# The last K products ahead of the last Q products, and three softmax tiles finished in the Gram stage

**Profile.** One profiled execution on the slowest core, in us unless ns is written; L12 is line 12 of the kernel. 1 busy time (PEld: TensorE's weight loads), 2 busy tenths in 40 slices (PEclk: granted clock), 3 DMA queues, 4 the chain that ended last, 5 costly groups with the idle time before them and its releaser, 6 DMA issues. The chain is left out here.

```text
span 488.6 us, 7652 instructions
## 1 busy us (share of the span) xinstructions
PE 459.7 (94%) x2334; PEld 376.0 (77%) x2334; DVE 338.7 (69%) x600; ACT 232.8 (48%) x455; POOL 279.7 (57%) x324
## 2 busy tenths in 40 slices
PE   4988999998999997999999999999989999899997
PEld 2766788886867786888878878888777788788885
DVE  5779988887789625655665788888788642565553
ACT  5873333332677733555543243333456643455553
POOL 2466544446599512877773444444468960487783
PEclk9998999999999998999999999999999999899999
DMA  7701011101123410334341111110100000033333
GB/s 249 270 23 44 26 39 43 43 23 37 49 64 98 143 43 1 108 130 130 129 152 65 43 44 43 43 43 21 43 1 1 2 0 0 23 130 129 130 129 109
DMA packets 19396, 34.74 MB, mean 71 GB/s; under 512 B 2572, under 2 KB 2600, under 8 KB 19368
## 3 DMA queue, kind: packets, MB, share of 16 engines
q1 hardware_dynamic: 19352, 34.38, 21.4%
q10 hardware_dynamic: 16, 0.00, 0.0%
HBM read 25.99 MB, written 8.39 MB: 70 GB/s over the span
## 5 line engine op out<-in xcount | busy, mean ns | idle before, releaser
L658 ACT ACTIVATE z<-PS,filmB,filmA 128x128 f32<-128x128 f32 x128 | 48.8, 457 | 62.5 <-PE PS L1079 62.5
L361 POOL TENSOR_TENSOR exp_q<-exp_q,rq 128x512 f32<-128x512 f32 x28 | 29.5, 1052 | 72.1 <-DVE rq L741 72.1
L500 ACT ACTIVATE exp_q<-eq 128x512 f32<-128x512 f32 (+1 forms) x32 | 20.2, 633 | 77.5 <-PE PS L1079 57.4
L1073 PE MATMUL PS<-Wk_high,zT_high 128*128 128x512 f32 x128 | 54.5, 426 | 0.1
L396 POOL TENSOR_TENSOR z_low<-z,z_high 128x512 fp32r<-128x512 f32 x32 | 45.3, 1422 | 15.3 <-ACT z_high L576 15.2
L1073 PE MATMUL PS<-Wo_high,ek_high 128*128 128x512 f32 x128 | 53.8, 420 | 0.2 <-DVE ek_low L1042 0.2
L1073 PE MATMUL PS<-Wq_high,zT_high 128*128 128x512 f32 x128 | 52.7, 412 | 0.0
L1075 PE MATMUL PS<-Wk_high,zT_low 128*128 128x512 f32 x128 | 51.4, 402 | 0.0
L1074 PE MATMUL PS<-Wk_low,zT_high 128*128 128x512 f32 x128 | 51.1, 399 | 0.0
L1073 PE MATMUL PS<-ek_high,z_high 128*128 128x512 f32 x128 | 51.0, 399 | 0.0
L1075 PE MATMUL PS<-Wo_high,ek_low 128*128 128x512 f32 x128 | 50.8, 397 | 0.0
(11 more groups left out here) (137 smaller groups left out, 1064.2 us busy)
## 6 DMA issues: line engine op xcount, KB each, us to landing
xs<-in_x SPq DMA_DIRECT2D x62, 256.0 KB, 2.7
out<-z SPq DMA_DIRECT2D x32, 256.0 KB, 2.1
z<-in_L_cond_film_emb_W SPq DMA_DIRECT2D x16, 256.0 KB, 2.7
k<-in_L_cond_Wk SPq DMA_DIRECT2D x4, 256.0 KB, 4.8
k<-in_L_cond_Wq SPq DMA_DIRECT2D x4, 256.0 KB, 7.0
eq<-in_L_cond_Wv SPq DMA_DIRECT2D x1, 1024.0 KB, 7.8
eq<-in_L_cond_film_out_W SPq DMA_DIRECT2D x1, 1024.0 KB, 7.2
z<-in_x SPq DMA_DIRECT2D x2, 256.0 KB, 2.7
```

The costliest lines, as they stand in the source:

```text
L361: g.tensor_tensor(heads(es[:, :]), heads(es[:, :]), per_head(rq[:, u, :]), ALU.mult).then_inc(en_ready, 1)
L658: a.activation(s32[:, u, cols], PS[:, T_BANK[u], cols], ACT.Silu, bias=filmB[:, c, b:b + 1], scale=filmA[:, c, b:b + 1]).then_inc(silu_rea ...
L1073: nc.tensor.matmul(out_ps, lh, rh, start=start, stop=False)
```

**Old kernel.**

| | before |
|---|---|
| time, median of 3 (range) | 490.25 us (489.56 to 490.88) |
| profiled execution: its time, its span | 490.64 us, 488.6 us |
| TensorE (PE) matmul busy | 459.7 us, 94% |
| VectorE (DVE) busy | 338.7 us, 69% |
| ScalarE (ACT) busy | 232.8 us, 48% |
| GpSimd (POOL) busy | 279.7 us, 57% |
| TensorE, 113.9 to 128.0 us (end of the first stage, first batch) | busy 12.42 of 14.10 us |
| TensorE, 128.0 to 182.0 us (Gram stage, first batch) | busy 52.98 of 54.00 us |
| TensorE, 349.5 to 365.0 us (end of the first stage, second batch) | busy 13.81 of 15.50 us |
| TensorE, 365.0 to 415.0 us (Gram stage, second batch) | busy 46.63 of 50.00 us |

**Task.**

```python
xn = _layernorm(x, norm_scale, norm_bias)
q, k, v = xn @ Wq + bq, xn @ Wk + bk, xn @ Wv + bv
k = jnp.where(mask, -jnp.inf, k)
v = jnp.where(mask, 0.0, v)
...
q = jax.nn.softmax(q, axis=-1)      # over the 32 features of a head
k = jax.nn.softmax(k, axis=2)       # over the 2048 rows
attn = jnp.einsum('bhse,bhsd->bhed', k, v)
y = jnp.einsum('bhtd,bhed->bhte', q, attn)
...
scale, shift = jnp.split(jax.nn.silu(emb) @ film_emb_W + film_emb_b, 2, axis=-1)
h = _layernorm(y, ...) * (1.0 + scale[:, None, :]) + shift[:, None, :]
return x + jax.nn.silu(h) @ film_out_W + film_out_b
```

**Patch.** At the end of the first stage the order of TensorE's work is changed from k14, k15, q14, q15 to k13, k14, k15, q13, q14, q15. Nine products of q13 stand ahead of the first transpose of the maximum and three behind it, then tile 12's softmax transposes, three products of q14, the second transpose of the maximum, and the rest. Since q13 now comes late, the transposed z of tile 13 is written to the third ring slot of exp(k). Tiles 13, 14 and 15 (before: 14 and 15) have the softmax of q finished by VectorE and ScalarE in the Gram stage. Their transposes stand ahead of the Gram products of tiles 6 and 10 and, for tile 15, behind the second attention product. The FiLM units start one tile earlier.

```diff
+        def zT_at(i, u):
+            if isinstance(i, int) and i % TILES == TILES - 3:
+                return tuple(t[:, RING - 1, :].rearrange("p (c t) -> p c t", c=C) for t in (ek_h, ek_l))
+            return zT_h[:, u, :, :], zT_l[:, u, :, :]
...
-            if 3 <= i <= 8:
-                return [i - 3]
-            return [6 + 2 * (i - 9), 7 + 2 * (i - 9)] if 9 <= i <= 13 else []
+            if 2 <= i <= 9:
+                return [i - 2]
+            return [8 + 2 * (i - 10), 9 + 2 * (i - 10)] if 10 <= i <= 13 else []
...
@@ GpSimd, end of the first stage
-                q_norm(TILES - 3, 1)
+                rstd_x(TILES - 2, 0)
+                q_norm(TILES - 5, 1)
+                q_shift(TILES - 4, 0)
+                rstd_x(TILES - 1, 1)
+                q_norm(TILES - 4, 0)
...
@@ ScalarE, Gram stage
                     if i == 2:
+                        exp_q(TILES - 3, 1)
+                    if i == 7:
+                        eT_keep(TILES - 3, 1)
                         exp_q(TILES - 2, 0)
-                    if i == 6:
+                    if i == 11:
                         eT_keep(TILES - 2, 1)
                         exp_q(TILES - 1, 1)
-                    if i == 10:
-                        eT_keep(TILES - 1, 1)
...
                 for c in range(1, C):
                     gt_keep(c)
+                act.wait_ge(te_done, n0 + TILES)
+                a.activation(eq[:, TILES - 1, :], PS[:, 4, :], ACT.Copy).then_inc(te_kept, 1)
...
@@ VectorE, end of the first stage
-                with dve.Fori(2 if b == 0 else 1, TILES // 2 - 1) as pair:
+                with dve.Fori(2 if b == 0 else 1, TILES // 2 - 2) as pair:
                     for u in range(2):
                         dve_step(pair * 2 + u, u)
+                dve_step(TILES - 4, 0)
+                stats(b, TILES - 1, 1)
+                zT_low(b, TILES - 2, 0)
+                normalize(b, TILES - 1, 1)
+                k_and_sums(TILES - 3, 1)
                 zT_low(b, TILES - 1, 1)
-                k_and_sums(TILES - 2, 0)
+                k_stage(TILES - 2, 0)
                 k_stage(TILES - 1, 1)
...
@@ VectorE, behind the maximum
-                q_add(b, TILES - 2, 0)
+                q_add(b, TILES - 3, 1)
                 ek_low(0)
                 sum_ek(0)
-                q_add(b, TILES - 1, 1)
+                q_add(b, TILES - 2, 0)
                 ek_low(1)
                 sum_ek(1)
+                q_add(b, TILES - 1, 1)
...
@@ VectorE, Gram stage
                     if i == 0:
+                        late_max(TILES - 3, 1)
+                    elif i == 1:
+                        late_shift(TILES - 3, 1)
+                    elif i == 2:
                         late_max(TILES - 2, 0)
-                    elif i == 1:
+                    elif i == 3:
+                        late_sum(TILES - 3, 1)
+                    elif i == 4:
+                        late_norm(TILES - 3, 1)
+                    elif i == 5:
                         late_shift(TILES - 2, 0)
-                    elif i == 2:
+                    elif i == 6:
                         late_max(TILES - 1, 1)
-                    elif i == 3:
+                    elif i == 8:
                         late_sum(TILES - 2, 0)
-                    elif i == 4:
                         late_norm(TILES - 2, 0)
-                    elif i == 5:
+                    elif i == 9:
                         late_shift(TILES - 1, 1)
-                    elif i == 7:
+                    elif i == 12:
                         late_sum(TILES - 1, 1)
-                    elif i == 8:
                         late_norm(TILES - 1, 1)
...
@@ TensorE, end of the first stage
-                with pe.Fori(2, TILES // 2 - 1) as pair:
+                with pe.Fori(2, TILES // 2 - 2) as pair:
                     for u in range(2):
                         p1_step(pair * 2 + u, u)
+                p1_step(TILES - 4, 0)
+                transpose_z(b, TILES - 2, 0)
+                project_k(TILES - 3, 1)
+                transpose_e(TILES - 5, 1)
                 transpose_z(b, TILES - 1, 1)
                 project_k(TILES - 2, 0)
-                transpose_e(TILES - 4, 0)
                 project_k(TILES - 1, 1)
-                project_q(TILES - 2, 0, slice(0, C // 2))
+                project_q(TILES - 3, 1, slice(0, C - 1))
 
 
                 pe.wait_ge(kmax_s, n0 + TILES)
                 transposes(4, colbuf[:, :]).then_inc(mt1, 1)
-                project_q(TILES - 2, 0, slice(C // 2, C))
+                project_q(TILES - 3, 1, slice(C - 1, C))
+                transpose_e(TILES - 4, 0)
+                project_q(TILES - 2, 0, slice(0, 1))
                 pe.wait_ge(mbig_s, b + 1)
                 transposes(5, colbuf[:, :]).then_inc(mt2, 1)
+                project_q(TILES - 2, 0, slice(1, C))
                 project_q(TILES - 1, 1)
-                transpose_e(TILES - 3, 1)
...
@@ TensorE, Gram stage and behind it
                 for i in range(TILES - 2):
-                    if i == 5:
+                    if i == 6:
+                        transpose_e(TILES - 3, 1, 7)
+                    if i == 10:
                         transpose_e(TILES - 2, 0, 7)
-                    if i == 9:
-                        transpose_e(TILES - 1, 1, 7)
                     gram(i)
...
                 attend(0, 0)
                 attend(1, 1)
+                pe.wait_ge(rden_ready, b + 1)
+                transpose_e(TILES - 1, 1, 4)
```

More of the change, by code:

```diff
@@ L386, in _ @@
                     q_shift(i, i % 2)
-                with pool.Fori(last // 2, TILES // 2 - 1) as pair:
+                with pool.Fori(last // 2, TILES // 2 - 2) as pair:
                     for u in range(2):
@@ L488, in zT_high @@
                     act.wait_ge(t_done, n0 + i + 1)
-                    need(act, q_done, n0 + i - 1)
-                    a.activation(zT_h[:, u, :, :], PS[:, 4 + u, :].rearrange("p (c t) -> p c t", c=C),
+                    need(act, q_done, n0 + (TILES - 4 if isinstance(i, int) and i == TILES - 1 else i - 1))
+                    a.activation(zT_at(i, u)[0], PS[:, 4 + u, :].rearrange("p (c t) -> p c t", c=C),
                                  ACT.Copy).then_inc(zTh_ready, 1)
@@ L553, in _ @@
                         high_parts("o")
-                with act.Fori(3, TILES // 2 - 1) as pair:
+                with act.Fori(3, TILES // 2 - 2) as pair:
                     for u in range(2):
                         p1_step(pair * 2 + u, u)
+                for i in range(TILES - 4, TILES - 2):
+                    p1_step(i, i % 2)
                 zT_high(TILES - 1, 1)
-                exp_q(TILES - 3, 1)
                 eT_keep(TILES - 4, 0)
@@ L570, in ek_high @@
                         act.wait_ge(o_done, n0)
+                    if i == RING - 1:
+                        act.wait_ge(q_done, n0 + TILES - 2)
                     act.wait_ge(ek_ready, n0 + i + 1)
@@ L597, in _ @@
                 ek_high(1)
-                eT_keep(TILES - 3, 1)
                 exp_k(2)
@@ L707, in zT_low @@
                 dve.wait_ge(zTh_ready, b * TILES + i + 1)
-                v.tensor_tensor(zT_l[:, u, :, :], PS[:, 4 + u, :].rearrange("p (c t) -> p c t", c=C),
-                                zT_h[:, u, :, :].bitcast(F32), ALU.subtract).then_inc(zTl_ready, 1)
+                high, low = zT_at(i, u)
+                v.tensor_tensor(low, PS[:, 4 + u, :].rearrange("p (c t) -> p c t", c=C),
+                                high.bitcast(F32), ALU.subtract).then_inc(zTl_ready, 1)
             def k_out(b, i, u, between=lambda: None):
@@ L728, in q_add @@
                 dve.wait_ge(q_done, b * TILES + i + 1)
-                need(dve, qsub_s, b * TILES + i - 1)
+                if not isinstance(i, int) or i < TILES - 2:
+                    need(dve, qsub_s, b * TILES + i - 1)
                 v.tensor_tensor(eq[:, i, :], PS[:, 2 + u, :], cq_b[:, :], ALU.add).then_inc(q_evac, 1)
@@ L896, in _ @@
                 k_shift(1)
-                q_add(b, TILES - 2, 0)
+                q_add(b, TILES - 3, 1)
                 ek_low(0)
                 sum_ek(0)
-                q_add(b, TILES - 1, 1)
+                q_add(b, TILES - 2, 0)
                 ek_low(1)
                 sum_ek(1)
+                q_add(b, TILES - 1, 1)
                 def late_max(i, u):
                     dve.wait_ge(q_evac, n0 + i + 1)
+                    dve.wait_ge(qsub_s, n0 + i - 1)
                     q_max(b, i, u)
@@ L1103, in project_k @@
                     need(pe, k_evac, n0 + i - 1)
+                    high, low = zT_at(i, u)
                     for c in range(C):
-                        last = three(PS[:, u, :], zT_h[:, u, c, :], zT_l[:, u, c, :], Wh["k"][:, c, :],
+                        last = three(PS[:, u, :], high[:, c, :], low[:, c, :], Wh["k"][:, c, :],
                                      Wl["k"][:, c, :], c == 0, c == C - 1)
@@ L1114, in project_q @@
```

(6 more changed lines are left out.)

**Forecast.** TensorE was taken as the bound, busy 459.7 of 488.6 us. Filled waits of 2.1, 3.2 and 0.9 us (6.2) less 2.0 us opened gave about 4.2 us net: 486.0 us, 8 in 10 between 484.2 and 488.4.

**Outcome.** The edit saved 1.6% of the run time.

| | before | after |
|---|---|---|
| time, median of 4 (range) | 490.56 us (489.56 to 492.14) | 482.93 us (482.85 to 483.31) |
| profiled execution: its time, its span | 490.64 us, 488.6 us | 482.92 us, 481.2 us |
| mean granted clock of TensorE in it | 0.989 | 0.996 |

The ratio is 0.9838 (95% interval 0.982 to 0.9857): 7.6 us less. That is faster, as forecast, but by almost twice the forecast 4.2 us, and outside the range of 484.2 to 488.4 us.

A forecast was written before the change was run, and what follows sets the result against it.

The forecast's parts named there:

- the late softmax normalisation: In the Gram stage, TensorE's 3.2 us of waiting for it should go almost wholly.
- the sum of 4.2 us: Whole kernel: 6.2 us of filled TensorE waits less 2.0 us of newly opened wait, net about 4.2 us.
- the new wait for tile 15's z: End of the first stage: TensorE waits for VectorE's normalised z, 1.0 us a batch, 2.0 us together.
- the waits for the maximum of k: End of the first stage: of 2.1 and 1.2 us waited over both batches, 2.1 us together gets filled.
- The cover that was booked: At the maximum of k: three more products cover 0.7 us and tile 12's softmax transposes 0.35 us, each batch.
- the wait for the first normalised y: Last stage, 4.0 us in two waits: tile 15's transposes move in, taking about 0.9 us together from the Gram stages.
- The feared side: Last Gram tiles, first batch: overloaded VectorE and ScalarE plus the wait for z give 491.8 us; slower was given 0.05.

**Why the prediction was too careful.**

**The main cause of the gain was seen rightly.** TensorE bounds the kernel, the change leaves its products as they are, and it fills TensorE's waits at the end of the first stage and in the Gram stage. Those waits (2.1 and 1.2 us for the maximum of k, 3.2 us for the late softmax normalisation, 6.5 us together) are all gone in the trace after, and the two stretches give 1.65 + 4.56 = 6.2 of the 7.4 us of span. The direction and the places were right.

**What failed is the sum of 4.2 us.** It took the chain behind k of tile 15 as fixed (worth 2.3 us more), it put TensorE's clock at nothing (1.65 us), and it priced the new wait for tile 15's z too high (by 0.7 us). Against these stand new waits for FiLM parts (about 1.6 us) and the tail (0.6 us). With 0.6 us of lost overlap at the three late-softmax waits, an estimate from the rows for the first two stages is 4.2 + 2.3 + 0.7 + 0.6 - 1.6 = 6.2 us, as measured; the turns add 1.65 and the tail takes 0.6 us, and 0.1 us was gained ahead of the change.

**Mis-sized: the waits for the maximum of k.** The prediction took the chain from k of tile 15 to the two transposes of its maximum as fixed and let the moved products cover 0.7 and the transposes 0.35 us of it, 2.1 us in both batches, which leaves about 0.35 + 0.25 us a batch uncovered. The chain itself became shorter. In the kernel before, GpSimd's three subtractions for z_low ran from 117.39 to 121.61 us beside it, and VectorE's last running maximum took 1.55 us and the widening 1.19 us. The new order moved tile 12's softmax transposes back, ScalarE keeps that tile ahead of making z_high, and so GpSimd starts only at 118.96 us. The two instructions take 0.69 and 0.43 us and TensorE waits for neither. In the kernel before, ScalarE's copies had ended before the first of the two began, so they are not what held VectorE up.

Two runs show that it is this and not the products in front alone. With the three z_high copies put ahead of that tile again in the changed kernel, the instructions took 1.77 and 1.20 us, the waits were back at 0.61 and 0.19 us, and the kernel took 485.5 instead of 482.9 us. With only those copies delayed in the kernel before, the instructions took 0.69 and 0.43 us, the first wait fell from 1.07 to 0.21 us and the second went. (That kernel took 488.8 instead of 490.5 us, but this is not the price: its Gram stages gave 0.9 us each back, and its clock did not fall at the turns.) The cover that was booked about held: with GpSimd back beside VectorE, the moved products and transposes took 0.89 us a batch off the two waits (from 1.69 to 0.80 us), against 1.05 us booked. But 2.5 us of the gain hang on GpSimd being out of VectorE's way, which the prediction did not look for: it read VectorE's order and not what GpSimd did at the same time.

The Trainium skill, "SBUF — State Buffer", section "Who interferes with whom", has the rule: VectorE shares one pair of SBUF ports with GpSimd, and an instruction with two SBUF inputs, or a copy or tensor_scalar in a two-port mode, contends with a GpSimd instruction that reads SBUF, while a reduction does not. The trace agrees: the maximum of two SBUF tiles and the widening were lengthened, and the reduction from PSUM took 0.69 us both times, with GpSimd busy beside it before and idle after. VectorE's next two subtractions, which have one input in PSUM, took 1.28 us together before, with GpSimd idle, and 1.29 us after, with GpSimd busy.

**Missing: TensorE's clock.** The prediction moved tile 15's softmax transposes into the wait for the first normalised y and booked only their own 0.9 us in all. In the kernel before, the granted clock fell from 1.00 to half behind that wait (1.97 and 2.04 us) for some 3.4 us in each batch; the page before hints at it with an 8 in each of the two slices of the clock row where the last stage begins (a third 8, at 37 to 49 us, is in both kernels). After, the wait is broken into the transposes and 1.53 or 1.60 us, the clock stays at 1.00 in both turns, and the turns are 0.85 and 0.80 us shorter.

All of that is the clock's. In three profiled turns the wait was whole (1.96 to 2.04 us) and the clock did not fall, and these took 14.60, 14.59 and 14.73 us from the first attention product to the fourth transposes of y, exactly as with the wait broken (14.59 to 14.61 us in the first batch, 14.72 to 14.74 in the second); with a fall it was 15.47 and 15.54 us. In the changed kernel with the transposes put ahead of the first attention product a fall cost 1.08 us (484.3 us in all). The prices differ, by the rows, because a fall also hides waits: at full clock TensorE waits 0.41 to 0.48 us for the SiLU's first low part, in the kernel before not at all, in that run 0.27 us behind the fall. Where TensorE waits longer than that anyway a fall costs nothing: early in the first stage both kernels have one behind a wait of 2.0 us, and where it stayed away (two of the other profiled kernels) a wait for GpSimd was 1.90 instead of 0.33 us and the work behind it came no sooner.

With tile 15's part alone added to the kernel before, the time was 486.4 us, 4.2 us less: its own wait in the Gram stage, its transposes and the clock.

**What decides a fall of the clock is not settled.** With the wait broken the clock held in all eight turns of the four profiled kernels that have it so. With the wait whole, about 2.0 us, it fell in three turns of six: both of the kernel before, one of the kernel with the transposes put ahead, none of the kernel with z_high delayed. The mean clocks of all the executions point the same way: 0.995 to 1.000 in the 16 executions of the kernels with the wait broken, 0.988 to 0.993 in 20 of the kernel before, 0.985 to 0.999 in the ten with z_high delayed. So at the turns a fall was seen only behind the whole wait, and the whole wait does not force it; that breaking it prevents the fall is likely and not proven. The time of an execution is not set by the clock alone: the kernel before took from 489.1 to 491.5 us at mean clocks of 0.992 to 0.993, and what moves it there stays open. The Trainium skill, "TensorE: Matmul & The Clock Gate", section "What's actually happening", says that the monitor behind the clock runs freely and does not start with the kernel; that fits with ten executions of one program at mean clocks from 0.985 to 0.999, but no run here tested it.

**Mis-sized the other way: the new wait for tile 15's z.** It was priced at 1.0 us a batch. The trace shows 0.42 us of idle; from the transposes in front to these it is 107.98 - 106.97 = 1.01 us where 0.35 are usual, so the break costs 0.66 us a batch. VectorE was about 0.3 us earlier with this z than in the kernel before (it starts 107.38 - 103.77 = 3.61 us behind the transpose of tile 14's z, before 107.78 - 103.88 = 3.90 us), because the same steps now run outside the loop; that reason is read from the order of the program and was not tested.

**Left out on both sides.** A wait costs more than its listed idle time, since the overlap of neighbouring matmuls is lost as well. Before the first maximum transpose the starts were 119.28 - 117.83 = 1.45 us apart against 0.23 in the stream, and the next product followed 0.41 instead of 0.35 us later, so 1.28 us for a listed 1.07. Seven filled waits make that about 1.5 us, which the prediction did not count; four of them stand at the maximum, inside the 2.3 us above. Against it, waits of 1.1 us for the FiLM low parts opened in the first batch, three of them, about 1.6 us with the lost overlap. With the FiLM units at their old tiles 0.9 us stayed, so the units are not the cause of most of it. At the longest of the three, 0.47 us, a late normalisation and the low part behind it each took 1.77 us beside GpSimd, where they take 0.69 us elsewhere: the third late tile and the same sharing with GpSimd, read from the rows and not tried by themselves. This is mainly why that batch gains 1.65 and the other 4.56 us; the first batch also had one wait fewer to lose. And the tail gave back 0.6 us, it seems by the same sharing: VectorE's last subtraction met GpSimd's last residual addition.

Timelines of VectorE and of GpSimd, the kernel before:

```profile
481.47 0.86 DVE L1042 TENSOR_TENSOR ek_low<-z,ek_high 128x512 fp32r<-128x512 f32 x1 [1.52 <-ACT ek_high L672]
...
480.50 1.29 POOL L432 TENSOR_TENSOR z<-xs,bo_rows 128x512 f32<-128x512 f32 x1 [1.70 <-DMA xs<-in_x]
```

The kernel after, with TensorE's wait for it:

```profile
473.49 1.38 DVE L1072 TENSOR_TENSOR ek_low<-z,ek_high 128x512 fp32r<-128x512 f32 x1 [1.51 <-ACT ek_high L687]
...
473.02 1.30 POOL L442 TENSOR_TENSOR z<-xs,bo_rows 128x512 f32<-128x512 f32 x1 [2.20 <-DMA xs<-in_x]
...
474.93 0.50 PE L1103 MATMUL PS<-Wo_high,ek_high 128*128 128x512 f32 x1 [0.44 <-DVE ek_low L1072]
```

Before, GpSimd had 0.32 us left when VectorE began (480.50 + 1.29 - 481.47), after 0.83 us, and VectorE took 0.52 us longer. This place is read from the rows and was not tried by itself.

**The feared side did not come.** The way to a slower kernel, 491.8 us, was an overload of VectorE and ScalarE in the last Gram tiles of the first batch. Of that only the FiLM waits of 1.1 us came.

**What to carry to other kernels.**

When work is moved, read what each neighbour engine does in the same microseconds as the critical chain: a VectorE step on SBUF that is long for its size (1.55 us where its like take 0.69) may be held up by GpSimd, and a wait behind it may be won by delaying GpSimd rather than by filling TensorE. Price a break in TensorE's stream by the distance of the starts and not by the listed idle time, and look at the granted clock behind each wait of about 2 us: work placed into such a wait went with a clock that held in all eight turns seen here, which was worth 0.8 us a turn beyond the work's own time. A fall costs something only where TensorE's speed sets the time behind it.

**What was unexpected of the hardware.**

- A VectorE maximum of two SBUF tiles of 128x512 takes 0.69 us alone and 1.55 to 1.77 us beside GpSimd's subtraction; a fill from four columns 0.43 us alone and 1.19 us beside it; a reduction from PSUM 0.69 us either way.
- One fall of the granted clock to half for about 3.4 us behind a wait of 2.0 us cost 0.80 to 1.08 us at a turn and nothing early in the first stage, and the same wait can come without a fall (three turns of six).
- A break in TensorE's stream of 128x512 matmuls costs about 0.2 us beyond its listed idle time (1.28 us for 1.07 us listed).
